# Mixing products of a unit issued as eight in every second step instead of four in each step

## What was changed

The mixing products of two neighbouring steps of a unit are issued together in the later of the two, before anything else of that step: parts 0 and 1 with part 1, parts 2 and 3 with part 3. By `mix_part`, parts 1 and 3 fall in steps 3 and 1 of the units that are then being scored, so steps 0 and 2 issue no mixing. All waits, buffers and the other engines' programs stay.

```diff
             for p in range(END):
                 u, part = mix_part(p)
-                if u is not None:
+                if u is not None and part % 2 == 1:
+                    mixing(u, part - 1)
                     mixing(u, part)
                 if out_unit(p) is not None:
                     out(out_unit(p))
```

## What the kernel has to compute

```python
def gat_layer(x, graph, W, b):
    h = x @ W
    s = jnp.einsum('bnd,bmd->bnm', h, h) * graph
    s = jnp.where(s == 0.0, NEG_INF, s)
    a = jax.nn.softmax(s, axis=2)
    return jnp.einsum('bnm,bmd->bnd', a, h) + b

heads = jax.vmap(lambda W, b: gat_layer(flow_x, graph, W, b))(Wh, bh)   # 8 heads
cat = jnp.moveaxis(heads, 0, 2).reshape(B, N, H * D)
x = jax.nn.leaky_relu(cat, negative_slope=0.01)
out = gat_layer(x, graph, W_out, b_out)
return jax.nn.leaky_relu(out, negative_slope=0.01)
```

## Where the time went without the edit

| | before |
|---|---|
| median of three runs | 2765.33 us |
| the profiled execution's own time | 2766.23 us |
| its span | 2764.4 us |
| TensorE matmul busy | 2574.6 us (93%) |
| VectorE busy | 2100.5 us (76%) |
| ScalarE busy | 1700.2 us (62%) |
| GpSimd busy | 1425.2 us (52%) |
| mean granted clock of TensorE | 0.973 |
| from 60 to 1930 us: TensorE, VectorE, ScalarE busy | 1846.19, 1629.72, 1385.99 us of 1870 |

### Its profile

One profiled execution on the slowest core, in us unless ns is written; L12 is line 12 of the kernel. 1 busy time (PEld: TensorE's weight loads), 2 busy tenths in 40 slices (PEclk: granted clock), 3 DMA queues, 4 the chain that ended last, 5 costly groups with the idle time before them and its releaser, 6 DMA issues. The chain is left out here.

```text
span 2764.4 us, 36661 instructions
## 1 busy us (share of the span) xinstructions
PE 2574.6 (93%) x13147; PEld 1299.8 (47%) x13147; DVE 2100.5 (76%) x2948; ACT 1700.2 (62%) x3107; POOL 1425.2 (52%) x381
## 2 busy tenths in 40 slices
PE   7999999999999999999999999996999779967883
PEld 4555455455555455545555545453444334434441
DVE  7898898898899889889889888883047730047886
ACT  5777777777777777777777777772100021228885
POOL 6777677677777677767677776761000124010002
PEclk9999999999999999999999999998999989989997
DMA  3000000000000000000000000001000000000001
GB/s 108 12 9 13 9 9 12 13 5 13 12 5 12 13 9 9 12 13 9 13 12 12 10 12 13 8 1 24 0 0 1 3 0 0 1 1 1 1 1 31
DMA packets 106641, 30.42 MB, mean 11 GB/s; under 512 B 96160, under 2 KB 97248, under 8 KB 106464
## 3 DMA queue, kind: packets, MB, share of 16 engines
q1 hardware_dynamic: 106464, 28.08, 5.0%
HBM read 25.70 MB, written 2.36 MB: 10 GB/s over the span
## 5 line engine op out<-in xcount | busy, mean ns | idle before, releaser
L591 POOL TENSOR_SCALAR st_floor_l<-st_tiles 128x1024 bf16<-128x1024 f32 x288 | 1305.4, 4533 | 525.8 <-DVE st_tiles L409 525.8
L504 ACT ACTIVATE st_weights_t<-st_turn 128x512 f32<-128x512 f32 x1152 | 624.2, 598 | 424.9 <-PE st_turn L318 424.8
L409 DVE TENSOR_TENSOR st_tiles<-st_S,graph 128x1024 f32<-128x1024 f32 x576 | 703.0, 1221 | 166.7 <-PE st_S L309 164.6
L497 ACT ACTIVATE st_tiles<-st_tiles,st_neg_max 128x1024 f32<-128x1024 f32 x576 | 666.4, 1157 | 12.1 <-DVE st_neg_max L422 11.8
L318 PEld LDWEIGHTS st_turn<-ident,st_tiles 128*128 128x128 f32 x4608 | 492.7, 141 | 258.3 <-issue 129.6
L318 PE MATMUL st_turn<-ident,st_tiles 128*128 128x128 f32 x4608 | 579.3, 278 | 5.7 <-ACT st_tiles L497 4.6
L309 PE MATMUL st_S<-st_x_t,st_q 64*128 64x512 f32 x2048 | 511.6, 617 | 1.8 <-ACT st_q L510 1.2
L332 PE MATMUL st_mix<-st_weights_t,x_cur 128*64 128x512 f32 x2048 | 495.9, 605 | 0.0
L422 DVE CUSTOM_DVE_ANT_0 st_tiles<-st_tiles,st_floor_e 128x1024 f32<-128x1024 f32 x288 | 352.5, 1224 | 7.6
L422 DVE CUSTOM_DVE_ANT_0 st_tiles<-st_tiles,st_floor_l 128x1024 f32<-128x1024 f32 x288 | 350.9, 1218 | 0.0
L332 PEld LDWEIGHTS st_mix<-st_weights_t,x_cur 128*64 128x64 f32 x2048 | 124.2, 136 | 329.8 <-issue 326.5
(11 more groups left out here) (165 smaller groups left out, 2262.5 us busy)
## 6 DMA issues: line engine op xcount, KB each, us to landing
st_scale<-st_scratch SPq DMA_DIRECT2D x128, 128.0 KB, 3.4
graph<-in_adj SPq DMA_DIRECT2D x8, 512.0 KB, 8.5
x_cur<-in_x SPq DMA_DIRECT2D x8, 256.0 KB, 4.7
out<-x_cur SPq DMA_DIRECT2D x8, 256.0 KB, 3.4
w_cheb<-in_L_gnn_weight SPq DMA_DIRECT2D x6, 256.0 KB, 5.3
st_scratch<-st_row_inv SPq DMA_DIRECT2D x64, 4.0 KB
st_head_w<-in_L_gnn_Wh SPq DMA_DIRECT2D x2, 256.0 KB, 4.1
st_out_w<-in_L_gnn_W_out SPq DMA_DIRECT2D x1, 256.0 KB, 10.9
```

Of the source, the lines that this page charges most:

```text
L409: dve.tensor_tensor(tiles[:, t % RING, :], S[:, slot, :], k["graph"][:, i, :], ALU.mult).then_inc(taken[slot], 1)
L497: act.activation(tiles[:, t % RING, :], tiles[:, t % RING, :], ACT.Exp, bias=neg_max[:, u % 4, i:i + 1], scale=-1.0, accum_out=row_sum[:, ...
L504: act.activation(weights_t[:, u % 2, g * TPH:(g + 1) * TPH, at(0, i, P)], bank.rearrange("p (t n) -> p t n", t=TPH), ACT.Copy).then_inc(fr ...
L591: pool.tensor_scalar(floor_l[:, p % 2, :], tiles[:, late(p) % RING, :], 0.0, NEG_HEADS, ALU.is_equal, ALU.mult).then_inc(floor_l_in, 1)
```

## Measured

Change in run time: +1.2%.

| | before | after |
|---|---|---|
| median of four runs each, side by side | 2765.35 us | 2799.71 us (2798.72 to 2800.35) |
| ratio | | 1.0124, 95% interval 1.0106 to 1.0141 |
| span of the profiled execution | 2764.4 us | 2797.7 us |
| TensorE matmul busy | 2574.6 us | 2587.3 us |
| mean granted clock of TensorE | 0.973 | 0.973 |

A forecast was written before the change was run, and what follows sets the result against it. The prediction took TensorE as the bound of the first layer. Over 72 units it set 40 us lost in waits against 14 us won from fewer shape changes: 26 us slower, 2791 us, range 2748 to 2822.

The forecast's parts named there:

- TensorE bounds the stage: First layer: TensorE's groups follow without a gap, ScalarE and VectorE have a little time left per step; double steps win nothing back.
- Gain from fewer changes of matmul shape: Merged mixing groups: each saves 0.10 us, twice in each of 72 units, about 14 us won.
- Wait for the exponential in step 0: Step 0 transposes want the tile at 4.72 us, ScalarE's second exponential ends at 4.91 us: about 0.2 us lost.
- Wait for the query's banks in step 2: Step 2 transposes: query holds two of three turn banks, ScalarE copies them late; about 0.35 us lost.
- Count of units: Gains and losses per unit were multiplied by 72 units.
- The rival forecast: Exponentials and copies come just in time, 144 saved shape changes leave 2751 us; faster by over 0.2% had chance 0.32.

## Review

### Why the prediction was right

**The main cause.** The change made the kernel 34.4 us slower (2765.35 to 2799.71 us) because the mixing that it took out of steps 0 and 2 of a unit had been covering work of ScalarE. The transposes of those steps took 2.27 and 2.41 us instead of 1.93: they waited for the exponential of the early tile in step 0, and in step 2 for a PSUM bank that the query still held. That is 0.82 us in a unit; the merged groups won 0.30 us; 64 head units make 33 us. The prediction had this mechanism and forecast 26 us: 0.55 us lost and 0.20 us won in each of 72 units. Part of that closeness is luck. All three terms of a unit were too small and the count of units too large, and with 64 units the forecast's own terms would have given 22 us.

**TensorE bounds the stage: right.** Its matmuls ran without a gap before, and the waits that the change opened account for the time: 33 of 34.4 us. No later, longer step won it back, since TensorE has nothing to catch up with. VectorE's waits for scores fell from 159.7 to 100.1 us in the first layer, while its waits for the output product, which now stands behind sixteen mixing instructions instead of eight, rose from 11.8 to 96.2 us; neither shows in the sum above. ScalarE and VectorE were busy for only 1385.99 and 1629.72 of 1870 us there, which says little: what counted was how far ahead of TensorE each result was ready.

**Gain from fewer changes of matmul shape: right in kind, too small.** Forecast 0.10 us for each merged group, measured 0.15 (3.59 us for sixteen instructions ahead of transposes, against 2 x 1.87). The forecast took only the change out of mixing and not the one into it: ahead of the output product, which keeps the shape, eight instructions took 1.77 us and sixteen 3.49, so eight without a change on either side take 1.72. The Trainium skill, page "TensorEngine Tiling (Array Packing)", section Key Properties, says that changing the tiling mode drains the engine. The trace agrees that a change costs, and the 0.15 us is its measured size here for leaving out one excursion into the mixing shape.

**Wait for the exponential in step 0: right, too small.** Forecast 0.2 us in a unit, measured 0.34. The forecast took the end of the exponential's own row (1081.11), but the tile is handed over after the reading of the row sums, at 1081.20, and the first weight load follows at 1081.25. When TensorE wanted the tile came out as forecast, 4.71 us after step 3's transposes began (1076.19 to 1080.90) against 4.72, but only because two errors cancelled: scores ahead of another shape take 1.92 us and not 1.82, and the weight loads of the late tile took 0.86 us and not half of 1.93. With only parts 2 and 3 merged, so that step 0 alone lost its mixing, the kernel took 2778.23 us against 2765.05. When ScalarE's copies were halved, the transposes of that step fell to 1.90 us.

**Wait for the query's banks in step 2: right, too small.** Forecast 0.35 us in a unit, measured 0.48. The bank came when forecast: the second group's loads began 5.54 us after the transposes of step 1 (1087.83 to 1093.37; forecast 5.5), after standing idle for 0.42 us. Too small was what is left behind it: the scores started at 7.12 us (1094.95), and the forecast had 7.0. With only parts 0 and 1 merged, so that step 2 alone lost its mixing, the kernel took 2783.42 us. Halving ScalarE's copies left the transposes at 2.33 us, as the query is filled too late for any copy to be in time; issuing the query ahead of the transposes of step 1 took the wait for it out of step 2 and put 0.39 us on step 1, and the kernel took 2830.88 us.

**Count of units: too large.** The forecast multiplied by 72; the eight output units took as long as before (27.05 against 27.10 us), and the account closes with the 64 head units.

**The rival forecast (nothing waits, and the saved changes of shape leave 2751 us): its condition failed.** Transposes straight behind scores are not slow in themselves: with ScalarE and the banks in time they took 1.89 and 1.90 us. Even with ScalarE's copies halved, though, the changed order stayed 19.5 us behind the old one with the same half copies (2775.96 against 2756.43 us), since the query's banks still held up step 2 (0.43 us in a unit) and VectorE's product the scores of step 0 (0.14 us).

**Consistent bubbles.** The Trainium skill, page "Perfetto Trace Analysis", section Optimization Strategy, says that the same gap, repeating on the engine that should be saturated, can mean too few buffers. Step 2 agrees: the same wait for `st_q`, the copies that free the query's banks, stands 61 times in the waits of TensorE after. That a fourth turn bank would take it away was not tried in any run. Step 0 does not show it: its wait is put down to the exponential. Whether a shortage of banks would have followed there was not separated, since halved copies bring both forward.

### What to carry to other kernels

When work of a saturated engine is grouped, look at the steps that it leaves: each must still be longer than what the other engines need to hand over the next tile and to free the next buffer, measured from the same start. Average busy shares do not show this; the distance between "ready" and "wanted" in each step does, and here 1.87 us of mixing hid waits of 0.34 and 0.48 us. A result that shares buffers with the main stream can carry its hold with it: at the one other place tried here, moving the query moved the wait.

### What the runs showed beyond that

ScalarE already cost TensorE a little in the kernel before: with ScalarE's copies halved and the order unchanged, the sixteen transposes of steps 0 to 2 took 1.90 us instead of 1.93, and the kernel 2756.43 us instead of 2765.05. The idle time of TensorE's matmul rows (5.7 us for these transposes) had not shown it. The waits that the profile names for the weight loads can mislead here: 102.6 us were put down to the exponentials before and 1.6 us with half copies, but those put down to "issue" rose from 126.5 to 227.2 us, so the sum stayed (229.1 and 228.8 us). It is the pause of about 0.8 us ahead of each group of transposes, under another name. What differs is inside a step. Weight loads of step 0 in the kernel before, and the first copy of that step on ScalarE:

```profile
1064.85 1.29 PEld L318 LDWEIGHTS st_turn<-ident,st_tiles 128*128 128x128 f32 x12 [0.81 <-ACT st_tiles L497]
1066.19 0.42 PEld L318 LDWEIGHTS st_turn<-ident,st_tiles 128*128 128x128 f32 x4
1065.54 0.60 ACT L504 ACTIVATE st_weights_t<-st_turn 128x512 f32<-128x512 f32 x1 [1.41 <-PE st_turn L318]
```

Most loads of a step start 0.11 us apart. The thirteenth, the first of the fourth group, starts 0.20 us after the twelfth (the median of 287 steps before), and 0.11 us after it with half copies. The fourth group needs the first group's bank again, and its loads begin here at 1066.19, just after the copy that frees this bank has ended (1065.54 + 0.60 = 1066.14). The load behind it follows after 0.06 us and makes up for part. So in the kernel before it was a bank that came slightly late in a step, not an exponential.
